# Zero masks half a group sooner, strip ends spread over seven groups, opening loads issued by ScalarE, three elementwise operations on GpSimd

**Trace summary.** How to read it: one execution, slowest core, us unless ns; L and a number is a source line. 1 busy time by engine, 2 the same in 40 slices (tenths; PEclk the granted TensorE clock), 3 DMA queues, 4 the chain that set the end, 5 groups by cost and what they waited for, 6 DMA issues and landing times.

```text
span 1188.6 us, 18132 instructions
## 1 busy us (share of the span) xinstructions
PE 1120.2 (94%) x7135; PEld 479.7 (40%) x7149; DVE 980.6 (83%) x570; ACT 904.2 (76%) x1172; POOL 50.5 (4%) x76
## 2 busy tenths in 40 slices
PE   3899999999999999999999999999999999999998
PEld 1433343334334433443344344444444444444443
DVE  7399889998987899789977987798778887877876
ACT  2678768887787778777887888778877788787863
POOL 2000000000000000000000000000000000010000
PEclk9999989999999999999999999999999999999999
DMA  8599979997998699769976987779767874587772
GB/s 353 195 369 387 381 279 362 391 380 286 347 383 331 252 346 395 282 239 349 378 262 254 341 309 275 273 285 336 281 253 253 336 266 183 216 284 271 282 275 89
DMA packets 46179, 356.77 MB, mean 300 GB/s; under 512 B 7504, under 2 KB 8528, under 8 KB 29712
## 3 DMA queue, kind: packets, MB, share of 16 engines
q10 hardware_dynamic: 28800, 299.91, 67.1%
q1 hardware_dynamic: 15072, 51.75, 12.0%
q0 software_dynamic: 2224, 3.97, 1.1%
HBM read 312.57 MB, written 41.94 MB: 298 GB/s over the span
## 4 chain that ended last, share of the span: by engine, by line
PE 66%; DVE 19%; ACT 6%; issue 5%; ACTq 2%; DMA 1%; POOL 0%; DVEq 0%; SPq 0%; POOLq 0%
PE l L483 22%; PE rank L461 10%; DVE deg_acc L990 10%; PE part L499 7%; PE tot L446 7%; PE rank L660 5%; PE part L660 5%; DVE mask L976 4%; ACT code L729 3%; PE part L461 2%; PE e L520 1%; PE e L545 1%; ACTq L736 1%; ACT mask L702 1%; ACT w_direct L724 1%
## 5 line engine op out<-in xcount | busy, mean ns | idle before, releaser
L483 PE MATMUL l<-adj,h_all 128*64 128x512 f32 x2048 | 529.7, 596 | 2.4 <-ACT neigh_t L748 2.4
L990 DVE TENSOR_TENSOR deg_acc<-deg_acc,adj 128x4096 f32<-128x4096 f32 x117 | 516.9, 4418 | 0.0
L976 DVE TENSOR_SCALAR mask<-adj 128x3072 bf16<-128x3072 f32 x128 | 225.3, 1760 | 99.6 <-PE rank L461 78.3
L461 PE MATMUL rank<-mask,here 128*64 128x512 bf16 x1264 | 245.2, 385 | 28.9 <-ACT code L729 20.8
L724 ACT ACTIVATE w_direct<-rank 128x512 int16<-128x512 f32 x312 | 181.0, 598 | 51.3 <-PE rank L461 45.4
L729 ACT ACTIVATE code<-rank 128x1024 uint8<-128x1024 f32 (+1 forms) x184 | 166.6, 911 | 55.4 <-PE rank L461 54.3
L483 PEld LDWEIGHTS l<-adj,h_all 128*64 128x64 f32 x2048 | 146.7, 137 | 79.3 <-issue 11.9
L461 PEld LDWEIGHTS rank<-mask,here 128*64 128x64 bf16 x1264 | 73.1, 109 | 225.7 <-issue 78.3
L702 ACT ACTIVATE mask<-adj 128x1024 bf16<-128x1024 f32 x128 | 135.1, 1056 | 2.3 <-DMA adj<-adj_t 2.3
L499 PE MATMUL part<-w_direct,support 128*64 128x512 bf16 x832 | 125.0, 379 | 0.0
L729 ACT ACTIVATE code<-part,rank_bias 128x1024 uint8<-128x1024 f32 x68 | 75.9, 1116 | 46.7 <-PE part L461 46.7
(11 more groups left out here) (158 smaller groups left out, 846.5 us busy)
## 6 DMA issues: line engine op xcount, KB each, us to landing
adj<-adj_t ACTq DMA_DIRECT2D x124, 2048.0 KB, 9.0
codes<-code ACTq DMA_DIRECT2D x76, 512.0 KB, 11.0
adj<-codes SPq DMA_DIRECT2D x42, 512.0 KB, 4.9
adj<-adj_t SPq DMA_DIRECT2D x4, 2048.0 KB, 17.2
mask<-codes SPq DMA_DIRECT2D x16, 512.0 KB, 5.1
code<-codes SPq DMA_DIRECT2D x9, 512.0 KB, 4.7
deg_acc<-codes SPq DMA_DIRECT2D x9, 512.0 KB, 4.4
mask<-before SPq DMA_DIRECT2D x256, 4.0 KB
```

Source lines behind the costliest of these rows:

```text
L461: ins = nc.tensor.matmul(bank[rows, chunks[c]], matrix[:, rows], mask[:, n % RING, k, chunks[c]], start=True, stop=True, skip_group_check= ...
L483: ins = nc.tensor.matmul(l0_ps[halves[c], :], h_all[:, place(tau), :], adj[:, n % SLOTS, cols], start=tau == 0, stop=True, skip_group_chec ...
L976: nc.vector.tensor_scalar(mask[:, n % RING, 0:OWN_TILE, :].rearrange("p k i -> p (k i)"), adj[:, n % SLOTS, 0:OWN_TILE * STRIP], 0.0, None ...
L990: nc.vector.tensor_tensor(deg_acc[:], deg_acc[:], adj[:, n % SLOTS, :], ALU.add).then_inc(deg_added, 1)
```

**Old kernel.**

| what | value |
|---|---|
| time, median of 3 | 1190.34 us |
| profiled execution, its own time | 1190.37 us |
| its span in the trace | 1188.6 us |
| granted TensorE clock, mean | 0.995 |
| TensorE busy (matmul) | 1120.2 us, 94% |
| VectorE busy | 980.6 us, 83% |
| ScalarE busy | 904.2 us, 76% |
| GpSimd busy | 50.5 us, 4% |
| moved by DMA | 356.77 MB, mean 300 GB/s |

**Computes.**

```python
h = jnp.maximum(_layernorm(x, axis=-1), 0.0)
deg = jnp.sum(adj, axis=1, keepdims=True)
neigh = adj @ h / (deg + 1.0)
x = x + jnp.concatenate([h, neigh], axis=-1) @ W.T        # layer 0
h = jnp.maximum(_layernorm(x, axis=-1), 0.0)
support = h @ weight                                      # layer 1
mask = (adj != 0).astype(support.dtype)
rank = jnp.cumsum(mask, axis=1)
deg = rank[:, -1:]
k = jnp.minimum(deg, 100.0)
pos = rank - (deg - k)
w = mask * jnp.where(pos > 0, 0.5 ** (k - pos), 0.0)
x = x + (w @ support + bias)
```

**Change tried.**

1. `OWN_TILE` goes from 3 to 0: ScalarE makes the mask of the first tile of a group and VectorE those of the other three. `find_zeros` is called three groups ahead, at the third tile of a group and behind its `fetch_before`, where it was called two groups ahead, in front of the second (or only) `relu` of the first tile.
2. The parts of a strip's end go into groups 0 to 7 of the next strip (TensorE: `end_h1t` at tile 2 of group 5, `end_support` and `end_own` in group 6) where they stood in groups 0 to 5 (`end_h1t` at tile 0 of group 4). `support` of a strip is then complete in group 7, so strip 5 has 8 direct groups where it had 10. The list as a whole has 50 direct groups in place of 52, and 78 stored ones in place of 76.
3. The nine loads that open the kernel (5 pieces of `x`, 4 groups of `adj`) are issued by ScalarE, not by SyncE. SyncE's queue is left with the small copies `mask<-before`.
4. Of a strip's end, adding `x`, subtracting the mean and squaring (each 128x512 f32) run on GpSimd, with VectorE's reduce and scale between them.
5. In the last group of a strip, `direct` stands before `l0` at the first tile.

```diff
--- before.py
+++ after.py
@@ -37,7 +37,7 @@
 GROUP = 4
 SLOTS = 4
 RING = 3
-OWN_TILE = GROUP - 1
+OWN_TILE = 0
 MAX_NEIGH = 100
 EPS = 1e-5
 SUPPORT_SCALE = 512.0
@@ -59,7 +59,7 @@
 ACT_DECODES = (2, 4)
 
 
-DIRECT_GROUPS = (0, 2, 4, 6, 8, 10, 10, 12)
+DIRECT_GROUPS = (0, 2, 4, 6, 8, 8, 10, 12)
 
 
 def build_program(nc, x_t, adj_t, rows_t, w_t, weight, bias, out_t):
@@ -238,6 +238,10 @@
         var_ready = sem("var_ready")
         std_ready = sem("std_ready")
         own_done = sem("own_done")
+        mixed = sem("mixed")
+        x1_added = sem("x1_added")
+        mean_ready = sem("mean_ready")
+        x1_squares = sem("x1_squares")
         dve_step = sem("dve_step")
 
         dec_dve = sem("dec_dve")
@@ -291,23 +295,6 @@
 
         @block.sync
         def _(sp):
-            def load(n):
-                sp.dma_start(adj[:, n % SLOTS, :], adj_groups[n]).then_inc(adj_in[n % SLOTS], 16)
-
-            def load_x(q):
-                t0, t1 = pieces[q]
-                sp.dma_start(x_all[:, t0:t1, :], x_t[:, t0:t1, :]).then_inc(x_in[q], 16)
-
-            load_x(0)
-            load_x(1)
-            load_x(2)
-            load(0)
-            load_x(3)
-            load(1)
-            load_x(4)
-            load(2)
-            load(3)
-
             def put_before(n):
 
                 sp.wait_ge(before_ready, n + 1)
@@ -381,6 +368,16 @@
                     for c in range(2):
                         pool.dma_start(support_v[F * c + row:F * c + row + TILES // 2, c, :], rows).then_inc(support_v_in, 16)
 
+            def x1_part(e):
+
+                pool.wait_ge(mixed, e + 1)
+                nc.gpsimd.tensor_tensor(t_a[:], t_b[:], x_all[:, own(e), :], ALU.add).then_inc(x1_added, 1)
+                pool.wait_ge(x1_added, e + 1)
+                pool.wait_ge(mean_ready, e + 1)
+                mean = st[:, 1, 0:TILES].unsqueeze(2).to_broadcast([P, TILES, F])
+                link(nc.gpsimd.tensor_tensor(t_b[:], t_a[:], mean, ALU.subtract))
+                nc.gpsimd.tensor_tensor(t_c[:], t_b[:], t_b[:], ALU.mult).then_inc(x1_squares, 1)
+
             def diagonal(t, value, base):
 
                 link(nc.gpsimd.affine_select(out=t, in_=t, compare_op=ALU.not_equal, fill=value, base=base,
@@ -396,7 +393,7 @@
                 diagonal(matrix[:], MAX_NEIGH * unit, 0)
                 link(nc.gpsimd.memset(matrix[:, 0:1], 0.0))
             pool.wait_ge(fills, 2)
-            for half, value, base in ((0, 0.0, -GROUP), (1, 1.0, -OWN_TILE)):
+            for half, value, base in ((0, 0.0, -OWN_TILE - 1), (1, 1.0, -OWN_TILE)):
                 rows = steps_z[:, half, :].rearrange("p (c q) -> p c q", c=2)
                 compare = ALU.is_ge if half == 0 else ALU.not_equal
                 link(nc.gpsimd.affine_select(out=rows, in_=rows, compare_op=compare, fill=value, base=base,
@@ -421,7 +418,9 @@
                     pool.wait_ge(rank_v_ready, s)
                 pool.dma_start(adj_v[:], rows_t[s]).then_inc(adj_v_in, 16)
                 if s:
+                    x1_part(s - 1)
                     first_supports(s - 1)
+            x1_part(strips - 1)
             first_supports(strips - 1)
             for s in range(strips - 1):
                 pool.wait_ge(y_ready, s + 1)
@@ -579,7 +578,7 @@
                                            skip_group_check=True)
                 ins.then_inc(own_ps, 1)
 
-            end_at = {(0, 0): [end_agg], (4, 0): [end_h1t], (4, 2): [end_support], (4, 3): [end_own]}
+            end_at = {(0, 0): [end_agg], (5, 2): [end_h1t], (6, 0): [end_support], (6, 2): [end_own]}
             early_at = {(12, 1): [end_ht], (13, 1): [end_linear], (15, 2): [end_degree]}
 
             pe.wait_ge(consts, 1)
@@ -606,14 +605,17 @@
                     opens = g == groups - 1 and k == 0
                     if opens:
                         rank(n, k, 1)
+                        for t in waiting:
+                            direct(t)
                     if n + 1 < total:
                         l0(n + 1, k)
                     if not opens:
                         rank(n, k, 1)
                     if k == totals_at and n + 2 < total:
                         totals(n + 2)
-                    for t in waiting:
-                        direct(t)
+                    if not opens:
+                        for t in waiting:
+                            direct(t)
                     waiting = [GROUP * n + k] if is_direct(n) else []
                     if s:
                         for part in end_at.get((g, k), []):
@@ -684,6 +686,13 @@
 
         @block.scalar
         def _(act):
+            def open_load(n):
+                act.dma_start(adj[:, n % SLOTS, :], adj_groups[n]).then_inc(adj_in[n % SLOTS], 16)
+
+            def load_x(q):
+                t0, t1 = pieces[q]
+                act.dma_start(x_all[:, t0:t1, :], x_t[:, t0:t1, :]).then_inc(x_in[q], 16)
+
             def fetch_before(n):
 
                 act.wait_ge(totals_done, n + 1)
@@ -698,8 +707,8 @@
                 act.wait_ge(adj_in[n % SLOTS], 16 * (n // SLOTS + 1))
                 if n >= RING:
 
-                    act.wait_ge(rank_done, 2 * GROUP * (n - RING + 1))
-                nc.scalar.activation(mask[:, n % RING, OWN_TILE, :], adj[:, n % SLOTS, OWN_TILE * STRIP:],
+                    act.wait_ge(rank_done, 2 * (GROUP * (n - RING) + OWN_TILE + 1))
+                nc.scalar.activation(mask[:, n % RING, OWN_TILE, :], adj[:, n % SLOTS, OWN_TILE * STRIP:(OWN_TILE + 1) * STRIP],
                                      ACT.Abs_reciprocal_sqrt, scale=ZERO_SCALE, bias=ZERO_BIAS).then_inc(zeros_ready, 1)
 
             def load(n):
@@ -788,11 +797,21 @@
                 nc.scalar.activation(piece_st[:, 5, pieces[q][0]:pieces[q][1]], piece_st[:, 3, pieces[q][0]:pieces[q][1]],
                                      ACT.Abs_reciprocal_sqrt).then_inc(std_ready, 1)
 
-            end_at = {(0, 1): [partial_copy], (0, 2): [rank_v_copy], (3, 0): [x1_std], (4, 1): [h1t_copy],
-                      (4, 3): [support_hi], (5, 1): [support_lo, own_copy]}
+            end_at = {(0, 1): [partial_copy], (0, 2): [rank_v_copy], (4, 0): [x1_std], (5, 2): [h1t_copy],
+                      (6, 1): [support_hi], (7, 1): [support_lo, own_copy]}
             early_at = {(12, 3): [ht_copy]}
             squares_at = {(0, 3): 3, (2, 0): 4}
             x_std_at = {(1, 2): 3, (2, 2): 4}
+
+            load_x(0)
+            load_x(1)
+            load_x(2)
+            open_load(0)
+            load_x(3)
+            open_load(1)
+            load_x(4)
+            open_load(2)
+            open_load(3)
 
             piece_squares(0)
             piece_squares(1)
@@ -804,6 +823,7 @@
             piece_squares(2)
             find_zeros(1)
             piece_std(2)
+            find_zeros(2)
             for n in range(total):
                 s, g = divmod(n, groups)
                 fetch_at = (3, 1) if n < PE_SUMS else (2, 1)
@@ -820,8 +840,6 @@
 
                             act.wait_ge(part_used, t - 1)
                     relu(n, k, 0)
-                    if k == 0 and n + 2 < total:
-                        find_zeros(n + 2)
                     relu(n, k, 1)
                     if k == 0 and n + SLOTS < total:
                         load(n + SLOTS)
@@ -831,6 +849,8 @@
                         fetch_before(1)
                     if (k, 1) == fetch_at and n + 2 < total:
                         fetch_before(n + 2)
+                    if k == 2 and 3 <= n + 3 < total:
+                        find_zeros(n + 3)
                     if s == 0 and (n, k) in squares_at:
                         piece_squares(squares_at[n, k])
                     if s == 0 and (n, k) in x_std_at:
@@ -973,8 +993,8 @@
                 if n >= RING:
 
                     dve.wait_ge(rank_done, 2 * GROUP * (n - RING + 1))
-                nc.vector.tensor_scalar(mask[:, n % RING, 0:OWN_TILE, :].rearrange("p k i -> p (k i)"),
-                                        adj[:, n % SLOTS, 0:OWN_TILE * STRIP], 0.0, None, ALU.not_equal
+                nc.vector.tensor_scalar(mask[:, n % RING, OWN_TILE + 1:, :].rearrange("p k i -> p (k i)"),
+                                        adj[:, n % SLOTS, (OWN_TILE + 1) * STRIP:], 0.0, None, ALU.not_equal
                                         ).then_inc(mask_ready, 1)
 
             def row_sums(n):
@@ -1015,7 +1035,7 @@
                 settled()
                 nc.vector.reciprocal(st[:, 10, 0:TILES], st[:, 9, 0:TILES]).then_inc(r_ready, 1)
 
-            def x1_mix(e):
+            def x1_scale(e):
 
                 dve.wait_ge(lin_done, e + 1)
                 dve.wait_ge(agg_done, e + 1)
@@ -1023,21 +1043,24 @@
                 if e:
                     dve.wait_ge(own_ps, e)
                 step(nc.vector.tensor_tensor(t_a[:], e1_ps[:].rearrange("p (t f) -> p t f", f=F), per_tile(10), ALU.mult))
+
+            def x1_mix(e):
+
                 settled()
```

(28 more changed lines are left out.)

**Estimate beforehand.** TensorE was taken to bound the loop where DMA keeps up, DMA from 60 to 135 us. Sum: 1190.3 - 3 (opening) - 6 (zeros) - 5 (strip ends) + 2 (stored groups) + 3 (last phase) = about 1181 us; range 1173 to 1188.

**After the run.** Slower: a run takes 0.74% more time than it did.

The changed kernel took 1199.13 us (median of 4 runs, 1197.74 to 1201.81), the kernel before 1190.60 us in the same comparison (4 runs, 1189.45 to 1192.12). The ratio is 1.0074 with a 95% interval of 1.0052 to 1.0095: slower by 8.5 us, where 9 us less were forecast, and outside the range.

A forecast was written before the change was run, and what follows sets the result against it.

The forecast's parts named there:

- over some 40 stored groups with DMA room I take 6 us off: Stored groups: ScalarE's mask moved behind the third code delays the fourth by some 0.3 us, where it cost 0.6; 6 us less.
- DMA sets the pace from 60 to 135 us at 382 GB/s: Stretch from 60 to 135 us: DMA is full at 382 GB/s, so only an earlier start helps there.
- Strip ends: Seven strip ends: 6.0 us of waits for t_c go as transposes come one and a half groups later; 5 us less.
- Last phase: Last phase: VectorE's 0.69 us add and two more operations go through GpSimd with two handovers; 3 us more.
- the strongest way to slower: Strip starts and last phase: GpSimd slows VectorE or runs several times longer, stalling 10 us or more; about 1196 us; slower 0.06.
- Opening: Kernel start: a small copy, waited on 3.2 us behind four 2 MB loads, lands early with loads on another queue; 3 us less.
- Two stored groups more: Two groups move from direct to stored: same TensorE work, but slower by their waits and codes; 2 us more.
- the three terms left: Forecast terms for the opening (3 us less), the strip ends (5 us less) and two groups moved to stored (2 us more).

**Why the prediction was wrong.**

**The main cause** is the new place of ScalarE's 1.05 us mask. In direct groups all tiles go through one PSUM bank, and the mask ahead of both halves of the fourth tile's relu held the bank up for longer than TensorE's other work covers: such a group takes 8.09 us in place of 7.75. On the kernel before, this point of the change alone cost 10.9 us (1202.84 against 1191.98 us). Undoing it alone in the changed kernel gave 9.2 us back (1199.1 to 1189.9), and with GpSimd's part of the change (add, subtraction and square of a strip's end) undone in both kernels 15.5 us (1199.5 to 1184.0), of which 3.3 us are a lower granted clock by the traces. With the same mask, of the same tile and as far ahead, but between the two halves of the fourth tile's relu, a direct group took 7.75 us again and the kernel 1192.7.

**The step that failed: "over some 40 stored groups with DMA room I take 6 us off".** This was the term for the new place of ScalarE's mask. I worked the new order through for the stored groups alone. Stored groups that follow each other late in a strip did fall from 6.70 to 6.33 us each, but that is few of them: on the kernel before, this point alone made the stored groups of the strips 1 to 7 shorter by 2.8 us in all, and strip 0 by 1.1 at most. For the direct groups, 50 in the changed kernel and 52 in the one before, I worked nothing out. On the kernel before, 49 of the 52 became 13.8 us longer together, by the steps between VectorE's masks. What led me there, 20.8 us of waits for codes in the profile before, is about stored groups only; beside it stood 3.5 us of waits for the direct weights, which said that the old place cost the direct groups almost nothing, and that was the thing about to be lost. A term of minus 6 should have been plus 9 to 13. The reading under it, that DMA sets the pace from 60 to 135 us at 382 GB/s, doesn't hold for the kernel before either: its stored groups took 6.70 us there as elsewhere, and with the new place 6.33 us there too.

**Strip ends, 5 us less for parts of them moved to later groups.** TensorE's waits for `t_c`, the input of the moved transposes, went from 6.0 us to none, but they don't come back as time: with ScalarE's mask and GpSimd's part both put back, the groups 0 to 8 are 0.22 us shorter in each of the strips 2 to 4, and about 1 us in all strips, since a wait of 0.38 us for ScalarE's code stands where one for `t_c` of 0.84 us stood, and the waits for codes are 24.3 us in all for 20.8. What took the rest of the 0.84 us is not shown. That the waits for `t_c` go was right; that the time goes with them wasn't.

**The fifth point of the change, to which the prediction gave no term.** With `direct` ahead of `l0` at the first tile of a strip's last group, that group is 0.39 us shorter in each of the strips 1 to 6: 2.4 us less.

**Last phase, 3 us more for GpSimd.** Its place was wrong: 0.1 to 1.5 us there, but beside the old place of ScalarE's mask about 1 us in each of the strips 1 to 6. I charged GpSimd's operations to the last phase alone and left the strips to the strongest way to slower; beside VectorE's row sum the square takes 5.10 us, 1.04 alone. In all it costs 6.0 us beside the old place of ScalarE's mask (1189.9 against 1183.95 us). Beside the new one the times show nothing (1199.1 against 1199.5 us), but by the starts of VectorE's masks it costs 0.4 us there in each of the strips 3 to 6 and 1.5 us in the last phase, and the kernel without it lost 3.3 us in strip 1 at a lower granted clock (0.74 for 0.91 over 145 to 165 us). That the longer waits for ScalarE's relus cover part of GpSimd's cost is argued, not shown.

**Opening, 3 us less for the first loads issued by ScalarE.** Too small: 5.7 us by the fourth group, 4.5 us at the end of strip 0. The copy of the counts no longer stands behind 8 MB of loads (the first rank starts at 23.8 us for 29.4). Of that, the earlier start of GpSimd's constants was not foreseen. It isn't what the gain rests on: where it stays away the first rank starts at 26.0 to 26.1 us, and at the end of strip 0 the gain is 4.3 and 4.9 us all the same.

**Two stored groups more, 2 us more.** Strip 5 became 2.2 us shorter than its neighbours and the last phase 3.7 to 4.9 us longer: 1.5 to 2.7 us net. Right.

With ScalarE's mask put back and GpSimd's part undone, the three terms left, minus 3, minus 5 and plus 2, would give 1184.3 us, and 1183.95 us was measured. That is luck: its trace has about minus 5.5 us up to the end of strip 0, minus 1 for the strip ends, plus 2.7 for the two groups, minus 2.4 for the fifth point, and minus 1.7 that goes with a higher granted clock in strip 1 (0.91 for 0.83). No run undoes the opening, the strip ends, the two groups or the fifth point alone; these sizes are read from the traces. The way to slower that I named, GpSimd slowing VectorE, does exist, with 6 us, but it isn't what made the changed kernel slower than before.

**What to carry to other kernels.**

An operation moved in the order of one engine has to be costed in every kind of group that the loop has, and above all in the kind where its old place cost nothing: a small wait in a row is what is at stake, not what can be ignored. Put such an operation where the reader of a buffer has slack, between two halves of a tile and not ahead of both when there is one bank, and not before its load has landed. A wait that goes is not yet time that goes: another may stand in its place. When a change has several points, a point whose undoing alone gives nothing may still cost several us, hidden behind another or behind a lower granted clock in the execution; undo both together, and compare the traces stretch by stretch with their clocks, before it is called free.

**What was not expected of the hardware.**

GpSimd's first `affine_select` started at 2.07 us, or only at 10.97 to 12.24 us after 9.2 to 10.5 us in which it waited for nothing that the profile shows. It was early in all four kernels whose GpSimd program has the three `tensor_tensor` operations in it, and late in the four without (before, the mask's new place alone, GpSimd's part undone alone and together with the mask's place), whichever engine issued the loads. In all of them two rows of a change of GpSimd's configuration stand in front of this `affine_select`, here in the kernel before and in the changed one:

```profile
L394 POOLq MODIFY_POOL_CONFIG  x2: 1/1/1, 1.8 to 1.8; - x2
```
```profile
L391 POOLq MODIFY_POOL_CONFIG  x2: 1/1/1, 2.0 to 2.0; - x2
```

Only in the first does the long wait follow. The kernels with the three operations have two more such rows near 151 us, in front of the first of the three:

```profile
L374 POOLq MODIFY_POOL_CONFIG  x2: 37/37/37, 151.1 to 151.2; - x2
```

The Trainium skill, "GPSIMD Engine Reference", section "Instruction dispatch", tells of GpSimd code that is loaded at run time, with about 6 us at its first call and no instruction in the profile for it. That the long wait is such a load fits the rows in kind; its length here is 9.2 to 10.5 us, and no run here takes it apart.

The contention lengthened GpSimd's work far more than VectorE's: the same 128x512 square took 1.04 us or 5.10 us, and the row sum beside it grew by 0.84 us.
